# Sixteen-head attention stage: 64x64 products in two column groups, the accumulator banks dealt out anew, and new engine orders

## The edit

The 64x64 products of LB1 and LB2 were written to one half of the partitions of two banks each (eight products to a bank, all in one column group of the array); they now alternate between two column groups and fill both halves of one bank, and ScalarE empties it in two copies. LA1's two copies are one. PSUM is three banks for pieces and five that K, the ra items and the rv items take in turn, in TensorE's order. The loop is written out, with new lists for the steady heads and lists of their own for iterations -1, 0, 13, 14, 15 and 16.

```diff
-            pj = [c3.enter_context(nc.psum_tensor(f"pj{i}", [P, 2, S], F32)) for i in range(2)]
-            pk1 = c3.enter_context(nc.psum_tensor("pk1", [P, 2, S], F32))
-            pk2 = c3.enter_context(nc.psum_tensor("pk2", [P, 2, P], F32))
-            ra = [c3.enter_context(nc.psum_tensor(f"ra{i}", [P, 512], F32)) for i in range(2)]
-            rv = [c3.enter_context(nc.psum_tensor(f"rv{i}", [P, 512], F32)) for i in range(2)]
+            pj = [c3.enter_context(nc.psum_tensor(f"pj{i}", [P, 2, S], F32)) for i in range(3)]
+            rg = [c3.enter_context(nc.psum_tensor(f"rg{i}", [P, 512], F32)) for i in range(5)]
...
-            ORDER = ("Z0 SO Z1 SQ Z2 K0 Z3 K1 P4 OUT0 K2 P5 OUT1 P6 OUT2 P7 OUT3 K3 LA1 OUT4 LA2 P0 OUT5 P1 LB1_0 LB1_1 LB2_0 OUT6 "
-                     "LB2_1 OUT7 P2 U1_0 U1_1 N21_0 N21_1 U2_0 U2_1 VT0 O0 P3 O1 VT1 O2 VT2 O3 VT3").split()
-            ORDER_A = ("SQ Z0 Z1 E0 E1 SO Z2 Z3 P4 W P5 SK S4 E2 S5 P6 P7 E3 LA1 S6 LA2 P0 S7 LB1_0 LB1_1 LB2_0 P1 LB2_1 S0 U1_0 U1_1 "
-                       "S1 U2_0 U2_1 P2 VT0 O0 P3 O1 S2 VT1 O2 VT2 O3 S3 VT3").split()
-            ORDER_V = ("D0 SO D1 SQ K0 D2 K1 OUT0 P4 OUT1 D3 P5 K2 OUT2 P6 OUT3 P7 K3 OUT4 P0 OUT5 OUT6 OUT7 P1 N21_0 N21_1 P2 O0 O1 "
-                       "P3 O2 O3").split()
-            RING_A = {"LA1": 1, "LA2": 1, "LB1": 2, "LB2": 2, "U1": 2, "U2": 2, "VT": 4}
-            RING_V = {"SQ": 1, "N21": 2, "O": 4, "SO": 1, "OUT": 8}
+            ORDER = ("Z0 SO Z1 P4 SQ K0 K1 Z2 OUT0 Z3 OUT1 OUT2 P5 OUT3 P6 K2 OUT4 P7 P0 LA1 K3 LA2 P1 OUT5 LB1 OUT6 LB2 "
+                     "P2 U1_0 U1_1 P3 N21_0 N21_1 OUT7 U2_0 U2_1 VT0 VT1 O0 O1 O2 O3 VT2 VT3").split()
+            ORDER_A = ("Z0 SQ E0 E1 E2 Z1 P4 S4 SK SO Z2 W P5 P6 Z3 LA1 S5 S6 E3 LA2 P7 P0 LB1 LB2 S7 U1_0 P1 S0 P2 U1_1 "
+                       "S1 P3 U2_0 U2_1 VT0 O0 O1 VT1 O2 S2 O3 VT2 S3 VT3").split()
+            ORDER_V = ("D0 D1 D2 SO SQ P4 K0 K1 OUT0 OUT1 P5 OUT2 K2 OUT3 P6 D3 OUT4 K3 P7 OUT5 P0 OUT6 P1 N21_0 N21_1 "
+                       "OUT7 P2 P3 O0 O1 O2 O3").split()
+            RING_A, RING_V = ("LA1", "LA2", "LB1", "LB2", "U1", "U2", "VT"), ("SQ", "N21", "O", "SO", "OUT")
...
+            OWN = {
+                -1: (
+                    ("P4 SQ K0 K1 P5 K2 P6 K3 P7 P0 P1 P2 VT0 VT1 VT2 P3 VT3").split(),
+                    ("P4 SQ S4 E0 SK W E1 P5 E2 E3 P6 S5 P7 S6 P0 S7 P1 S0 VT0 P2 S1 P3 VT1 VT2 S2 VT3 S3").split(),
+                    ("D0 D1 P4 D2 SQ D3 K0 K1 K2 K3 MIX P5 P6 P7 P0 P1 P2 P3").split(),
+                ),
+                0: (
+                    ("Z0 P4 P5 Z1 SQ K0 Z2 Z3 K1 P6 P7 K2 K3 LA1 LA2 P0 LB1 P1 LB2 P2 U1_0 U1_1 N21_0 N21_1 U2_0 U2_1 "
+                     "VT0 VT1 P3 O0 O1 O2 O3 VT2 VT3").split(),
+                    ("P4 Z0 P5 SQ E0 S4 Z1 E1 Z2 E2 E3 S5 W SK P6 Z3 LA1 P7 LA2 S6 LB1 LB2 P0 S7 U1_0 P1 U1_1 S0 U2_0 P2 "
+                     "U2_1 S1 P3 VT0 S2 VT1 O0 O1 O2 O3 VT2 S3 VT3").split(),
+                    ("D0 P4 D1 P5 SQ D2 D3 K0 K1 K2 P6 K3 P7 P0 N21_0 N21_1 P1 P2 P3 O0 O1 O2 O3").split(),
+                ),
+                NG - 3: (
+                    ("Z0 SO Z1 P4 SQ K0 P5 Z2 OUT0 Z3 OUT1 OUT2 P6 K1 P7 K2 OUT3 OUT4 LA1 K3 LA2 OUT5 P0 LB1 OUT6 P1 LB2 "
+                     "P2 U1_0 U1_1 N21_0 N21_1 OUT7 U2_0 P3 U2_1 VT0 O0 VT1 O1 O2 VT2 O3 VT3").split(),
+                    ("Z0 SQ Z1 P4 P5 E0 Z2 S4 SK E1 SO P6 W E2 E3 S5 P7 LA1 Z3 LA2 LB1 S6 P0 LB2 S7 U1_0 U1_1 S0 P1 U2_0 "
+                     "P2 U2_1 VT0 S1 O0 P3 VT1 O1 O2 S2 S3 O3 VT2 VT3").split(),
+                    ("D0 D1 D2 SO P4 SQ P5 K0 OUT0 D3 OUT1 OUT2 K1 K2 OUT3 OUT4 P6 K3 P7 OUT5 P0 OUT6 N21_0 N21_1 OUT7 "
+                     "P1 P2 O0 P3 O1 O2 O3").split(),
+                ),
+                NG - 2: (
+                    ("P4 SO SQ Z0 K0 K1 P5 K2 P6 K3 Z1 OUT0 OUT1 OUT2 LA1 OUT3 P7 LA2 OUT4 LB1 Z2 LB2 OUT5 U1_0 OUT6 "
+                     "U1_1 OUT7 N21_0 N21_1 U2_0 U2_1 Z3 VT0 O0 VT1 O1 O2 VT2 VT3 O3").split(),
+                    ("P4 E0 SQ SO S4 E1 Z0 E2 E3 P5 LA1 P6 Z1 S5 P7 LA2 LB1 LB2 U1_0 Z2 U1_1 U2_0 S6 S7 SK U2_1 VT0 O0 "
+                     "Z3 VT1 O1 VT2 O2 O3 VT3").split(),
+                    ("D0 SO P4 SQ D1 K0 K1 D2 D3 K2 K3 OUT0 OUT1 P5 OUT2 P6 OUT3 P7 OUT4 OUT5 OUT6 OUT7 N21_0 N21_1 O0 "
+                     "O1 O2 O3").split(),
+                ),
+                NG - 1: (
+                    ("Z0 SO Z1 Z2 OUT0 OUT1 Z3 OUT2 LA1 OUT3 LA2 OUT4 OUT5 LB1 OUT6 LB2 OUT7 U1_0 U1_1 N21_0 N21_1 U2_0 "
+                     "U2_1 O0 O1 O2 O3").split(),
+                    ("Z0 SO Z1 LA1 LA2 LB1 LB2 Z2 U1_0 U1_1 U2_0 U2_1 O0 O1 Z3 O2 O3").split(),
+                    ("SO OUT0 OUT1 OUT2 OUT3 OUT4 OUT5 OUT6 OUT7 N21_0 N21_1 O0 O1 O2 O3").split(),
+                ),
+                NG: (
+                    ("SO OUT0 OUT1 OUT2 OUT3 OUT4 OUT5 OUT6 OUT7").split(),
+                    ("SO").split(),
+                    ("SO OUT0 OUT1 OUT2 OUT3 OUT4 OUT5 OUT6 OUT7").split(),
+                ),
+            }
...
+                    self.items_te, self.items_a, self.items_v = (present(order) for order in OWN.get(b, (ORDER, ORDER_A, ORDER_V)))
+                    pieces, ring_a, ring_v = ([i for i in self.items_te if kind(i) in kinds] for kinds in (("P", "Z"), RING_A, RING_V))
+                    self.pbase, self.abase, self.vbase = behind.ends if behind else (0, 0, 0)
+                    self.ends = (self.pbase + len(pieces), self.abase + len(ring_a), self.vbase + len(ring_v))
+                    self.pbank, self.bank, self.pieces_behind, self.users_behind = {}, {}, {}, {}
+                    for i in pieces:
+                        self.pbank[i] = pj[len(PIECES) % 3]
+                        self.pieces_behind[i] = PIECES[-3] if len(PIECES) >= 3 else None
+                        PIECES.append((self, i))
+                    for i in self.items_te:
+                        for user in ((i + "a", i + "b") if kind(i) == "K" else (i,) if kind(i) in RING_A + RING_V else ()):
+                            self.bank[user] = rg[len(USERS) % 5]
+                            self.users_behind[user] = USERS[-5] if len(USERS) >= 5 else None
+                            USERS.append((self, user))
...
+            ITERATIONS, PIECES, USERS = [], [], []
+            for group in range(-2, NG + 1):
+                ITERATIONS.append(Iteration(group, ITERATIONS[-1] if ITERATIONS else None))
...
                         elif item == "LA1":
                             a.wait_ge(a_full, it.a(item))
-                            bank = it.abank[item]
-                            for end in (C64, P):
-                                ins = a.copy(p1[end - C32:end].rearrange("p m (i h) -> p m h i", h=2),
-                                             bank[end - C32:end].rearrange("p (m h i) -> p m h i", h=2, i=HR))
-                            ins.then_inc(a_free, 1)
+                            bank = it.bank[item]
+                            a.copy(p1[:].rearrange("p m (i h) -> p m h i", h=2),
+                                   bank[:].rearrange("p (m h i) -> p m h i", h=2, i=HR)).then_inc(a_free, 1)
                         elif item == "LA2":
                             a.wait_ge(a_full, it.a(item))
-                            bank = it.abank[item][:].rearrange("p (m t) -> p m t", t=C32)
+                            bank = it.bank[item][:].rearrange("p (m t) -> p m t", t=C32)
                             a.copy(rf[0:C32, :, C32:C64], bank[0:C32])
                             a.copy(t64[C32:C64].rearrange("p m (h j) -> p m h j", h=2)[:, :, :, 0:HR],
                                    bank[C32:C64].rearrange("p m (i h) -> p m h i", h=2))
                             a.copy(rf[C64:C64 + C32, :, C64 + C32:P], bank[C64:C64 + C32]).then_inc(a_free, 1)
-                        elif k == "LB2":
-                            i = number(item)
-                            a.wait_ge(a_full, it.a(item))
-                            a.copy(rf[0:C64, 8 * i:8 * i + 8, C64:P],
-                                   it.abank[item][0:C64].rearrange("p (m t) -> p m t", t=C64)).then_inc(a_free, 1)
-                        elif k == "LB1":
-                            i = number(item)
-                            if isinstance(b, int) and b == 0 and i == 0:
+                        elif item == "LB1":
+                            if b == 0:
                                 a.wait_ge(mixed, 2 * NT)
                             a.wait_ge(a_full, it.a(item))
-                            a.copy(p2[:, 8 * i:8 * i + 8, :].rearrange("p m (j h) -> p m h j", h=2),
-                                   it.abank[item][C64:P].rearrange("p (m h j) -> p m h j", h=2, j=C32)).then_inc(a_free, 1)
+                            for e in range(2):
+                                ins = a.copy(p2[:, e:NM:2, :].rearrange("p m (j h) -> p m h j", h=2),
+                                             it.bank[item][C64 * e:C64 * (e + 1)].rearrange("p (m h j) -> p m h j", h=2, j=C32))
```

(99 more changed lines are left out.)

82 lines of the change are left out of this document (42 added, 40 removed).

## What the kernel has to compute

```python
xn = _layernorm(x)                       # x is [4, 256, 256]
mixed = xn @ w_qkv; z = xn @ w_z         # 16 key heads, 32 value heads of 128
mixed = silu(causal_conv1d(mixed, conv_w))          # 4 taps
q, k, v = split(mixed); q = l2norm(q); k = l2norm(k)
beta = sigmoid(b); g = -exp(A_log) * softplus(a + dt_bias)
def step(St, inp):                       # gated delta rule, 256 steps
    St = St * exp(g_t)
    v_old = einsum('bhk,bhkv->bhv', k_t, St)
    St = St + k_t[..., None] * ((v_t - v_old) * b_t)[:, :, None, :]
    return St, einsum('bhk,bhkv->bhv', q_t, St)
core = rmsnorm(core) * norm_weight * silu(z)
x = x + core @ w_out + moe(xn)           # moe: 8 experts, top 2, and a shared expert
```

## Baseline

| what | before |
|---|---|
| time, median of 3 (lowest, highest) | 1246.62 us (1239.14, 1247.43) |
| time of the profiled execution, and its span | 1249.67 us, 1247.8 us |
| busy over the span: PE, DVE, ACT, POOL | 1095.9, 840.0, 650.7, 522.6 us |
| 660 to 900 us (240 us, steady): PE, DVE, ACT, POOL busy | 219.50, 192.94, 150.88, 123.61 us |
| 250 to 300 us (first head's front): PE, DVE busy | 23.53, 41.96 us |
| 1140 to 1200 us (last elimination): PE, DVE busy | 39.69, 25.53 us |
| mean granted TensorE clock, 660 to 900 us; 1200 to 1248 us | 0.96; 0.78 |
| LB1 products (L1330), LB2 products (L1337), PE busy in all | 34.8 us, 38.0 us |

### Profiler output for the unedited kernel

One profiled execution on the slowest core, in us unless ns is written; L12 is line 12 of the kernel. 1 busy time (PEld: TensorE's weight loads), 2 busy tenths in 40 slices (PEclk: granted clock), 3 DMA queues, 4 the chain that ended last, 5 costly groups with the idle time before them and its releaser, 6 DMA issues.

```text
span 1247.8 us, 22351 instructions
## 1 busy us (share of the span) xinstructions
PE 1095.9 (88%) x8190; PEld 827.2 (66%) x8190; DVE 840.0 (67%) x1469; ACT 650.7 (52%) x1192; POOL 522.6 (42%) x1140
## 2 busy tenths in 40 slices
PE   4999999855898988999898989898988989898857
PEld 3886666523576776768585867676776768586745
DVE  4622222288768778787969796978788787979304
ACT  3431122145575757476666657575657475666512
POOL 2520000157272818273645546372828273644510
PEclk9999999988899999899899999998999899999959
DMA  9820110232223141413131313223241413121111
GB/s 329 338 105 26 47 43 22 75 110 95 41 95 85 75 106 41 123 29 115 33 111 33 111 36 108 41 102 69 83 116 42 120 28 115 33 86 34 33 33 43
DMA packets 155099, 103.18 MB, mean 83 GB/s; under 512 B 125168, under 2 KB 139120, under 8 KB 151664
## 3 DMA queue, kind: packets, MB, share of 16 engines
q1 hardware_dynamic: 153456, 97.56, 26.6%
q0 software_dynamic: 1536, 4.20, 1.0%
HBM read 79.77 MB, written 21.95 MB: 82 GB/s over the span
## 4 chain that ended last, share of the span: by engine, by line
PE 49%; DVE 21%; issue 3%; ACT 3%; POOL 2%; SPq 1%; DMA 1%; POOLq 0%; DVEq 0%
DVE conv L1114 7%; PE pj L1246 6%; DVE eg L1123 6%; PE rv L1380 5%; DVE nm L1151 5%; PE pj L1248 5%; PE pj L1247 5%; PE ra L1347 5%; PE rv L1363 4%; PE pk L1287 3%; PE ra L1337 3%; PE ra L1330 2%; PE rv L1355 2%; PE rv L1364 2%; PE ra L1297 1%
## 5 line engine op out<-in xcount | busy, mean ns | idle before, releaser
L963 POOL TENSOR_TENSOR rows<-rows,halves 128x126 f32<-128x126 f32 (+22 forms) x496 | 189.1, 381 | 393.7 <-DMA halves<-n_scratch 356.1
L1114 DVE SCALAR_TENSOR_TENSOR conv<-pj,taps,conv 128x510 f32<-128x510 f32 (+2 forms) x384 | 285.1, 744 | 69.6 <-ACT conv L1003 60.5
L1246 PE MATMUL pj<-xhi,whi 128*128 128x512 f32 x384 | 182.4, 475 | 77.2 <-DVE conv L1114 74.3
L966 POOL TENSOR_TENSOR rows<-rows 128x126 f32<-128x126 f32 (+22 forms) x496 | 197.3, 398 | 38.9
L1246 PEld LDWEIGHTS pj<-xhi,whi 128*128 128x128 f32 x384 | 75.2, 196 | 130.2 <-DVE conv L1114 86.4
L1248 PE MATMUL pj<-xhi,wlo 128*128 128x512 f32 x384 | 157.5, 410 | 0.0
L1247 PE MATMUL pj<-xlo,whi 128*128 128x512 f32 x384 | 157.2, 409 | 0.0
L1151 DVE SCALAR_TENSOR_TENSOR nm<-pk,wneg,eg 128x512 f32<-128x512 f32 (+1 forms) x256 | 139.5, 606 | 23.2 <-PE pk L1290 23.2
L1380 PE MATMUL rv<-wo,gated 128*128 128x256 f32 x512 | 147.4, 415 | 1.7 <-DVE acc L1220 1.4
L1003 ACT ACTIVATE conv<-pj,taps 128x512 f32<-128x512 f32 x128 | 87.6, 685 | 110.0 <-PE pj L1248 109.5
L1123 DVE TENSOR_TENSOR_SCAN eg<-eg,start 128x256 f32<-128x256 f32 x128 | 120.0, 979 | 0.5
(11 more groups left out here) (197 smaller groups left out, 1999.7 us busy)
## 6 DMA issues: line engine op xcount, KB each, us to landing
eg<-eg_scratch SPq DMA_DIRECT2D x16, 1536.0 KB, 8.5
wraw<-w_heads SPq DMA_DIRECT2D x16, 776.0 KB, 7.7
w1a<-w_up SPq DMA_DIRECT2D x10, 1024.0 KB, 9.7
halves<-n_scratch SPq DMA_DIRECT2D x32, 256.0 KB, 3.7
w2a<-w_down SPq DMA_DIRECT2D x8, 512.0 KB, 11.9
wo<-w_out SPq DMA_DIRECT2D x16, 256.0 KB, 6.0
n_scratch<-nm SPq DMA_DIRECT2D x128, 32.0 KB, 1.7
r_scratch<-rows SPq DMA_DIRECT2D x16, 256.0 KB, 2.0
```

The lines of the kernel that those rows point to most:

```text
L963: gp.tensor_tensor(tmp, rb[:, 0:r, t:t + 1].to_broadcast([P, r, w]), nb[:, t:t + 1, t + 1:].to_broadcast([P, r, w]), ALU.mult).then_inc(el ...
L966: gp.tensor_tensor(rb[:, 0:r, t + 1:], rb[:, 0:r, t + 1:], tmp, ALU.add).then_inc(elim, 1)
L1114: v.scalar_tensor_tensor(out=y, in0=it.pbank[item][:, :, 0:S - s], scalar=taps[par][:, piece(j)[0], KS - 1 - s:KS - s], in1=y, op0=ALU.mul ...
L1246: te.matmul(bank, whi[par][w], xhi[:, k, cols], start=(k == 0), stop=False)
```

## Expected

TensorE, and closely behind it the blocks' round trip through DRAM and GpSimd, were taken to bound the loop. Savings of 31 us in heads, 8 at the end and 3 at the start gave 1205 us, between 1178 and 1230.

## Timing with the edit

Faster: a run takes 5.7% less time than it did.

The changed kernel takes 1174.69 us, median of 4 (1173.11 to 1175.29), beside 1244.65 us for the kernel before on the same chip: a ratio of 0.9426, 95% interval 0.9405 to 0.9447. The two profiled executions span 1173.2 and 1247.8 us. In the run of the old kernel with one scan moved, the profiled execution took 1253.89 us, over 1.5% above the fastest of its ten, and is left out of the time given for that run.

A forecast was written before the change was run, and what follows sets the result against it.

The forecast's parts named there:

- the later K3: Steady heads: K3 stands behind LA1, just ahead of LA2; the round trip to the next LA2 leaves about 56 us.
- the floor of a head: Steady heads: a period of about 56 us, so 2.4 us a head come of five, 31 us over 13 heads.
- The third bank for pieces: PSUM: takes most of the 55.0 us TensorE waited for VectorE's convolution, some 3 us a head at best.
- The column groups: LB1 and LB2 on TensorE: two groups should halve both, 1 us each, 2 us a head.
- The ends: End: last K3 ahead of output products fills a 16.6 us wait, 8 us; start: keys ahead of combining experts, 3 us.
- The strongest rival: Every head: five-bank rotation and later K3 make LA2 wait for blocks; period 58.5 us, only ends gain, 1243 us.

## Review

### Why the prediction was wrong

The direction was right and the size was not: 1205 us, at least 1178, was forecast, and 1174.69 us measured; the forecast saving of 42 us became 70. By the profiled executions, 74.6 us apart, a steady head gained 4.13 us where 2.4 were forecast, and the two ends 25 us where 11 were.

**Main cause.** Most of the gain is in the engine orders. With the old orders put back into the changed kernel, banks and column groups kept, it took 1227.95 us: the orders are worth 53 us where everything else is in place. The prediction had 11 us for them at the ends and, in the steady heads, only a cost, the later K3. What they did there is to take away TensorE's waits for VectorE. Between 390 and 1030 us TensorE waited 26.0 us for VectorE's nm (what it makes of K's products, emptying their banks) and 5.5 us for its acc (the running sum of the output products) under the old orders, and 1.3 us for nm under the new ones, while its wait for the blocks rose from 14.4 to 26.3 us. Leaving 2.8 us a head of VectorE's convolution out agrees with it: in the old kernel that brought 20 us (1247.47 to 1227.36 us), in the new one 1 us (1174.69 to 1173.67 us). The 20 us are less than the 53, so how much of the orders' worth is VectorE's lateness alone stays open. Moving the scans alone to the front changed the old kernel by 0.4% (0.1 to 0.7% by its interval), so that one move isn't it; which of the other moves in the three lists count most was not taken apart.

**The step that failed: the floor of a head.** The prediction said that K3 behind LA1 leaves a period of about 56 us, and so took 2.4 us a head, 31 us in all. It gave no sum for the 56; its round trip of 53.5 us from the write of the blocks to the landing and the 2.5 us from LA2 (743.09 us) to the next write (745.54 us) in the kernel before would add up to it. Measured were 54.35 us, 4.1 us less per head and 49.6 us over twelve. The two terms don't add up to one loop. The blocks of head n, once back, release LA2 of head n, and the write of head n+1 doesn't wait for that, as K3 stands ahead of LA2; TensorE then goes once through its list, to the write of head n+2. So the loop covers two heads: in the changed kernel 53.5 us of round trip (706.16 to 759.61 us) and 55.4 us from LA2 to the write after next (814.96 us), 108.8 us for two heads, 54.4 each. That the two parts add up to two heads is no test, as both are cut from one stretch between two writes. What shows that the round trip is in the loop is that LA2 waited for the blocks in each of eleven heads, 2.4 us on average. Two other kernels show the span of two heads: in the old kernel with its scans first, and in the changed kernel with the old orders, heads alternate (55.2 and 61.2 us; 54.2 and 59.1 us), and LA2 waits for the blocks in five of eleven. In the kernel before, LA2 didn't wait for a transfer in its steady heads, and one pass through the list, 58.5 us, was the period.

How low the floor is was not shown. The new orders and column groups together shortened the way from LA2 to the write after next by 5.7 us (61.1 to 55.4). TensorE's own work over a head fell from 53.7 to 50.9 us (its busy time was 587.15 and 598.95 us of 640, at 58.48 and 54.35 us a head), and its waits other than for the blocks from 4.8 to 1.1 us. With K3 moved ahead of LA1 the changed kernel took 1178.42 us: K3's product was ready 3.5 us before VectorE came to it, so the write stood where it had been. In the changed kernel VectorE is no longer what TensorE waits for, but it is close behind.

If LA2 waits for its blocks in every head, a microsecond taken from the list should shorten a head by half a microsecond. This is worked out from the loop; the one run that bears on it added 1.5 us of products a head, which cost 0.49 us, and there LA2 waited in only eight of eleven heads.

**The third bank for pieces** was given 3 us a head at best, for the 55.0 us in which TensorE waited for the convolution. Under the old orders it removed that wait and not the time (1227.95 us with three banks, 1224.86 with two, within their scatter); the 43.3 us of the wait turned into 26.0 us of waiting for VectorE's nm, 5.5 us for its acc and 14.4 in place of 8.1 us for the blocks. So the wait was there a symptom taken for a cause: the late one was VectorE. What the third bank is worth under the new orders was not measured.

**The column groups were sized well where they run, and badly in what they bring.** The prediction had 1 us off each of LB1 and LB2; busy time fell from 34.8 to 19.9 us and from 38.0 to 18.5 us over 16 heads, 0.9 and 1.2 us a head. With the groups one after the other the changed kernel took 1190.51 us, 16 us more. But only 0.49 us a head of that are in the steady heads; 5.1 us are at the start and 6.6 us at the end, where TensorE's granted clock was 0.50 and the two steps took 3.24 us each, in place of 1.10 and 1.17 us at a granted clock of 1.00 in the changed kernel. The two records of 0.86 us that the prediction set beside the four column groups as "in one group" are products over all 128 columns of the array; the like comparison is 32 records of these steps in 1.10 us alternating and in 1.84 us in turn. The Trainium skill, TensorEngine Tiling (Array Packing), Key Properties, says that different tiles can load weights and multiply in parallel; the trace agrees (32 records in 1.10 us), and adds that the issues had to alternate between the tiles: in turn they took 1.84 us.

**The ends were sized too low.** 8 us for the end and 3 for the start were forecast; 12.5 and 12.5 us were measured. At the end 6.6 us went again with the products issued in turn, and 6.4 us with the old orders. The distance between the writes of the last two heads was 56.6 us before and 50.8 after, and the wait ahead of the last LA1, 16.6 us before, is 6.9 us after. At the start the old orders gave 8 of the 12.5 us back, and the products in turn 5.1.

**The strongest rival** had the later K3 and the single rotation make LA2 wait for its blocks in every head, at 58.5 us a head. LA2 does wait in every head (26.3 us over eleven), but at 54.35 us.

### What to carry to other kernels

In a software-pipelined loop with a long round trip, write down over how many iterations the loop closes before adding terms: here it closed over two, so the round trip of 53.5 us and one pass through the list of 55.4 us made two heads and not one. Short and long iterations in turn, with the wait for the transfer in every second one, are a sign of it. When an engine waits for a buffer, look first at whether the engine that empties it is late: here, under the old orders, a further buffer only renamed the wait, while less work for the emptying engine brought 20 us. When two engines are nearly level, relieving one alone can bring nothing, as with K3 moved ahead of LA1 (1178.42 us) and with less convolution (1173.67 us) in the changed kernel (1174.69 us). A product that is hidden in the steady state can still be worth most at the ends: of 16 us for the overlap of the 64x64 products, about 12 lay at the two ends.

### What the runs showed of the hardware

A scan on VectorE was held up while GpSimd subtracted. Before, GpSimd's wlo took 3.46 us from 786.88 us, and the two scans issued at 788.04 us took 3.44 us, where the two of the same shape at 780.31 us took 1.40 (VectorE's timeline and GpSimd's, before):

```profile
780.31 1.40 DVE L1123 TENSOR_TENSOR_SCAN eg<-eg,start 128x256 f32<-128x256 f32 x2
...
788.04 3.44 DVE L1123 TENSOR_TENSOR_SCAN eg<-eg,start 128x256 f32<-128x256 f32 x2
```

```profile
786.88 3.46 POOL L943 TENSOR_TENSOR wlo<-wraw,whi 128x1536 fp32r<-128x1536 f32 x1
```

In the changed kernel the convolution, which reads one input from PSUM, ran beside the same subtraction (747.45 to 750.92 us) without any delay, three in 2.31 us from 748.38 us. The Trainium skill, SBUF — State Buffer, Who interferes with whom, says that a VectorE instruction with two SBUF inputs contends with a GpSimd instruction that reads SBUF, and one with at most one doesn't. By that rule, the trace agrees on both counts. The scans' busy time fell from 120.0 to 94.0 us with the new orders, yet the kernel before gained 0.4%, at most 0.7% by its interval, from having them ahead of the rest. The hold-up, some 1.5 us a head (120.0 to 95.9 us over 16 heads in that run), was nearly free: TensorE's wait for the blocks rose in its place from nothing to 17.2 us between 390 and 1030 us, and its wait for nm from 1.9 to 18.3 us.

In the kernel with the groups in turn, TensorE waited 5.6 us for the last blocks, and the granted clock was 0.50 (1.2 GHz) in the stretch behind that wait, from 1150 to 1163 us. There LB1 and LB2 took 3.24 us each; from 776 to 782 us, at a granted clock of 0.95, they had taken 1.84 and 1.90 us.
